# Where the second attention's first batch gets its output, projection and norm: before the expert block, or in the attention's last steps

## The edit

Batch 0's output transposition, division, transposition back, projection, residual sum and layer norm move from the start of `experts` into `attention1`. TensorE does its parts in steps 57 to 62, in the place of the two unread products; VectorE does the rest, the copy of the transposed context (`cxT`) included, which ScalarE made before. After its last product TensorE runs 14 unread ones. `experts` starts with `turn_x3(0)`, which no longer waits. The class `Norm` moves out of `experts` unchanged. Batches 1 to 3 stay where they were.

```diff
 class Plan1:
+        self.TAIL = 4 * self.G - self.LEAD // 2
...
 attention1, TensorE:
+            def turn_o(t):
+                if t >= 2:
+                    pe.wait_ge(cx, t - 1)
+                for w in range(W):
+                    mm = pe.transpose(PS[:, t % 2, w * P:(w + 1) * P], M.o[:, w, t * P:(t + 1) * P], M.ident[:])
+                mm.then_inc(oT, 1)
+
+            def turn_cx(t):
+                pe.wait_ge(cx, t + 1)
+                if t:
+                    pe.wait_ge(cxT_c, t)
+                pe.transpose(PS[:, 2, 0:P], M.cx[t % 2][:], M.ident[:]).then_inc(cxT, 1)
+
+            def project_cx(t):
+                pe.wait_ge(cxT_c, t + 1)
+                if t:
+                    pe.wait_ge(x3, t)
+                pe.matmul(PS[:, 3, 0:D], M.cxT[t % 2][:], M.Wo1[:], start=True, stop=True).then_inc(y, 1)
...
                         pe.wait_ge(freed, len(A.order))
-                        warm(2, 0)
+                        if k - A.TAIL < TPB:
+                            turn_o(k - A.TAIL)
+                        if 0 <= k - A.TAIL - 1 < TPB:
+                            turn_cx(k - A.TAIL - 1)
+                        if 0 <= k - A.TAIL - 2 < TPB:
+                            project_cx(k - A.TAIL - 2)
                     score_t(k + 1, 3)
                 product(k)
+            warm(14, 0)
...
 attention1, VectorE:
+            link = Links(dve, own)
+            norm = Norm(nc, M, link, 0)
+            dve.wait_ge(doubled, 3)
+            for t in range(TPB + 2):
+                if t < TPB:
+                    dve.wait_ge(oT, t + 1)
+                    if t >= 2:
+                        dve.wait_ge(cxT, t - 1)
+                    heads = PS[:, t % 2, :].rearrange("p (h e) -> p h e", e=32)
+                    link(nc.vector.reciprocal(M.rden[:, t % 2, :], heads[:, :, DH1]))
+                    nc.vector.tensor_tensor(M.cx[t % 2][:].rearrange("p (h e) -> p h e", e=DH1), heads[:, :, 0:DH1],
+                                            spread(M.rden[:, t % 2, :], DH1), ALU.mult).then_inc(cx, 1)
+                if 1 <= t <= TPB:
+                    dve.wait_ge(cxT, t)
+                    if t >= 3:
+                        dve.wait_ge(y, t - 2)
+                    nc.vector.tensor_copy(M.cxT[(t - 1) % 2][:], PS[:, 2, 0:P]).then_inc(cxT_c, 1)
+                if t >= 2:
+                    dve.wait_ge(y, t - 1)
+                    nc.vector.tensor_tensor(M.x[:, t - 2, :], M.x[:, t - 2, :], PS[:, 3, 0:D], ALU.add).then_inc(x3, 1)
+            dve.wait_ge(x3, TPB)
+            norm.statistics(lambda t: M.x[:, t, :])
+            norm.guess()
+            norm.step()
+            norm.step()
+            norm.scale(lambda t: M.x[:, t, :], lambda t: M.x[:, t, :], x3)
...
 experts, TensorE:
             def turn_x3(b):
-                pe.wait_ge(x3, b + 1)
+                if b:
+                    pe.wait_ge(x3, b)
...
-            turn_o(0)
-            for t in range(TPB + 1):
-                if t + 1 < TPB:
-                    turn_o(t + 1)
-                if t:
-                    project_cx(t - 1)
-                if t < TPB:
-                    turn_cx(t)
             turn_x3(0)
             route(0)
...
 experts, ScalarE:
-            for t in range(TPB):
-                take_cxT(t)
             take_x3T(0)
             high_x3T(0)
...
 experts, VectorE:
             link(nc.vector.memset(M.comb[:], 1.0 / WSCALE))
-            divide(0)
-            for t in range(TPB):
-                if t + 1 < TPB:
-                    divide(t + 1)
-                add(t)
-            dve.wait_ge(y_added, TPB)
-            before.statistics(x_of(0))
-            before.guess()
-            before.step()
-            before.step()
-            before.scale(x_of(0), x_of(0), x3)
             take_lo(0)
```

More of the change, by code:

```diff
@@ L445, in _, with __init__, statistics, step @@
             dve.wait_ge(prep, 7)
+class Norm:
+    def __init__(self, nc, M, link, at):
+        tiles = slice(at, at + TPB)
+        self.nc, self.link = nc, link
+        self.stats, self.mv = M.stats[:, tiles, :], M.mv[:, tiles, :]
+        self.v, self.r, self.u = M.std[:, tiles], M.rstd[:, tiles], M.std[:, at + TPB:at + 2 * TPB]
+    def statistics(self, src):
+        for t in range(TPB):
+            ins = self.nc.vector.bn_stats(self.stats[:, t, :], src(t))
+        self.link(ins)
+    def step(self):
+        nc, link = self.nc, self.link
+        link(nc.vector.scalar_tensor_tensor(out=self.u, in0=self.r, scalar=-0.5, in1=self.v, op0=ALU.mult, op1=ALU.mult))
+        link(nc.vector.tensor_tensor(self.u, self.u, self.r, ALU.mult))
+        link(nc.vector.scalar_tensor_tensor(out=self.r, in0=self.u, scalar=1.5, in1=self.r, op0=ALU.add, op1=ALU.mult))
+    def guess(self):
+        nc, link = self.nc, self.link
+        for t in range(TPB):
+            ins = nc.vector.bn_aggr(self.mv[:, t, :], self.stats[:, t, :])
+        link(ins)
+        link(nc.vector.tensor_scalar(self.v, self.mv[:, :, 1], EPS_LN, None, ALU.add))
+        link(nc.vector.tensor_scalar(self.r.bitcast(mybir.dt.int32), self.v.bitcast(mybir.dt.int32), -0.5, 1597463007.0,
+                                     ALU.mult, ALU.add))
+        self.step()
+    def scale(self, out, src, done):
+        for t in range(TPB):
+            ins = self.nc.vector.tensor_scalar(out(t), src(t), self.mv[:, t, 0:1], self.r[:, t:t + 1],
+                                               ALU.subtract, ALU.mult)
+        ins.then_inc(done, 1)
 class Plan1:
@@ L515, in attention1 @@
         doubled = sem("doubled")
+        oT = sem("oT")
+        cx = sem("cx")
+        cxT = sem("cxT")
+        cxT_c = sem("cxT_c")
+        y = sem("y")
+        x3 = sem("x3")
+        own = sem("own")
         block = ctx.enter_context(nc.Block())
@@ L612, in _ @@
             nc.gpsimd.tensor_tensor(M.x[:], M.x[:], M.bo[:].rearrange("p (o d) -> p o d", o=1).broadcast_to([P, NT, D]),
-                                    ALU.add)
+                                    ALU.add).then_inc(doubled, 1)
             take_v(3)
@@ L1439, in tile @@
         return i if r == 0 and 0 <= i < TPB else None
[L1441 to L1451, removed]
 def experts(nc, M):
@@ L1458, in experts @@
     NF, U, N = A.NF, A.U, A.N
-    I32 = mybir.dt.int32
     ctx = ExitStack()
@@ L1497, in turn_o @@
             def turn_o(t):
-                last = t - 2 if t < TPB else t - 1
-                if last >= 0:
-                    pe.wait_ge(cx, last + 1)
+                if t:
+                    pe.wait_ge(cx, t)
                 for g in range(4):
-                    mm = pe.transpose(PS[:, A.turned_bank(t), g * P:(g + 1) * P], M.o[:, g, t * P:(t + 1) * P], M.ident[:])
+                    mm = pe.transpose(PS[:, 5, g * P:(g + 1) * P], M.o[:, g, S + t * P:S + (t + 1) * P], M.ident[:])
                 mm.then_inc(oT, 1)
@@ L1506, in turn_cx @@
                 pe.wait_ge(cx, t + 1)
[L1507 to L1513, removed]
+                if t:
+                    pe.wait_ge(cxT_c, t)
+                pe.wait_ge(lsub, t // TPB + 1)
+                pe.transpose(PS[:, 6, 0:P], M.cx[t % 2][:], M.ident[:]).then_inc(cxT, 1)
             def project_cx(t):
                 pe.wait_ge(cxT_c, t + 1)
[L1517 to L1523, removed]
+                if t:
+                    pe.wait_ge(y_added, t)
+                pe.wait_ge(x3T_l, t // TPB + 1)
+                pe.matmul(PS[:, 7, 0:D], M.cxT[t % 2][:], M.Wo1[:], start=True, stop=True).then_inc(y, 1)
             def turn_x3(b):
-                pe.wait_ge(x3, b + 1)
+                if b:
+                    pe.wait_ge(x3, b)
                 for t in range(TPB):
@@ L1588, in _ @@
                     if A.tile(u, 0) is not None:
-                        turn_o(TPB * b + A.tile(u, 0))
+                        turn_o(TPB * (b - 1) + A.tile(u, 0))
                     if A.tile(u, 3) is not None:
-                        turn_cx(TPB * b + A.tile(u, 3))
+                        turn_cx(TPB * (b - 1) + A.tile(u, 3))
                     if A.tile(u, 6) is not None:
-                        project_cx(TPB * b + A.tile(u, 6))
+                        project_cx(TPB * (b - 1) + A.tile(u, 6))
                     if u == 25:
@@ L1604, in take_cxT @@
                     act.wait_ge(y, t - 1)
-                nc.scalar.activation(M.cxT[t % 2][:], PS[:, A.back_bank(t), 0:P], ACT.Copy).then_inc(cxT_c, 1)
+                nc.scalar.activation(M.cxT[t % 2][:], PS[:, 6, 0:P], ACT.Copy).then_inc(cxT_c, 1)
             def take_x3T(b):
@@ L1637, in _ @@
                     if A.tile(u, 7) is not None:
-                        take_cxT(TPB * b + A.tile(u, 7))
+                        take_cxT(TPB * (b - 1) + A.tile(u, 7))
                     if u == 29:
@@ L1662, in divide @@
                     dve.wait_ge(cxT, t - 1)
-                heads = PS[:, A.turned_bank(t), :].rearrange("p (h e) -> p h e", e=32)
+                heads = PS[:, 5, :].rearrange("p (h e) -> p h e", e=32)
```

(16 more changed lines are left out.)

## The program it belongs to

```python
def _L1_attn_ref(X, W_in, b_in, W_out, b_out, gamma, beta):
    ...
    attn = jax.nn.softmax(scores, axis=-1)
    ctx = jnp.einsum('bhqk,bhkd->bhqd', attn, v)
    ctx = ctx.transpose(0, 2, 1, 3).reshape(b, s, d)
    return ctx @ W_out + b_out + X

x = _layernorm(x + _L1_attn_ref(x, ...), axis=-1)

def _L1_ffn_ref(x, router_w, w_fc, w_proj, shared_fc, shared_proj):
    logits = flat @ router_w.T
    ...                                  # top 2 of 8 experts, weights combine
    for e in range(E):
        out = out + _mlp(flat, w_fc[e], w_proj[e]) * combine[:, e:e + 1]
    out = out + _mlp(flat, shared_fc, shared_proj)

x = _layernorm(x + _L1_ffn_ref(x, ...), axis=-1)
```

## Where the time went without the edit

| what | us |
|---|---|
| median of 3 executions (905.71 to 920.15) | 906.39 |
| profiled execution | 902.0 |
| its span | 900.2 |
| TensorE, VectorE, ScalarE, GpSimd busy in the span | 739.3, 759.6, 669.1, 178.6 |
| VectorE busy between 640 and 650 us (the attention's last steps) | 0.00 |
| TensorE busy between 660 and 665 us (the norm in the expert block) | 0.16 |
| one `turn_cx` transposition | 0.27 to 0.33 |

### One profiled run, no edit

How to read it: one execution, slowest core, us unless ns; L and a number is a source line. 1 busy time by engine, 2 the same in 40 slices (tenths; PEclk the granted TensorE clock), 3 DMA queues, 4 the chain that set the end, 5 groups by cost and what they waited for, 6 DMA issues and landing times. The chain is left out here.

```text
span 900.2 us, 14754 instructions
## 1 busy us (share of the span) xinstructions
PE 739.3 (82%) x5016; PEld 347.8 (39%) x5016; DVE 759.6 (84%) x1489; ACT 669.1 (74%) x1420; POOL 178.6 (20%) x206
## 2 busy tenths in 40 slices
PE   6689889989987677632378999999969999999995
PEld 2333333343333233212233111111236667666664
DVE  5999999999999866477757999999348899899986
ACT  3899999998899533623055888898838888878784
POOL 0000000000000000000009627000004555555463
PEclk9899999989899899955579999999979999999998
DMA  4111121111140230260001000100000000000000
GB/s 157 47 59 36 36 71 36 36 58 49 35 144 1 73 80 0 72 211 0 1 20 51 2 7 30 36 2 2 1 0 2 2 2 14 2 2 12 2 13 13
DMA packets 34091, 31.93 MB, mean 35 GB/s; under 512 B 4896, under 2 KB 29728, under 8 KB 34016
## 3 DMA queue, kind: packets, MB, share of 16 engines
q1 hardware_dynamic: 33872, 30.85, 10.6%
q10 hardware_dynamic: 144, 0.13, 0.0%
HBM read 14.13 MB, written 1.05 MB: 17 GB/s over the span
## 5 line engine op out<-in xcount | busy, mean ns | idle before, releaser
L783 DVE TENSOR_REDUCE neg_max<-PS 128x2 f32<-128x1024 f32 x128 | 149.8, 1220 | 13.4 <-PE PS L630 12.0
L373 DVE TENSOR_REDUCE neg_max<-PS 128x2 f32<-128x1024 f32 x128 | 155.8, 1218 | 4.6 <-PE PS L231 4.2
L1653 POOL CAST exp_ring<-exp_ring 128x512 f16<-128x512 f32 x144 | 115.6, 804 | 198.1 <-ACT exp_ring L1632 197.9
L738 ACT ACTIVATE exp_ring<-PS 128x512 f32<-128x512 f32 x256 | 137.4, 601 | 17.7 <-PE PS L662 17.3
L1791 DVE TENSOR_TENSOR exp_ring<-exp_ring 128x512 f16<-128x512 f32 x144 | 105.0, 746 | 13.6 <-POOL exp_ring L1653 5.2
L1562 PE MATMUL PS<-w_high,exp_ring 128*128 128x128 f16 x576 | 103.9, 219 | 12.2 <-DVE exp_ring L1791 11.3
L1627 ACT ACTIVATE exp_ring<-PS 128x512 f32<-128x512 f32 x144 | 85.8, 596 | 33.1 <-PE PS L1550 28.6
L240 PE MATMUL PS<-ident,exp_ring 128*128 128x128 f32 x512 | 85.1, 291 | 26.2 <-ACT turned L315 25.4
L1565 PE MATMUL PS<-w_high,exp_ring 128*128 128x128 f16 x576 | 103.7, 219 | 0.0
L1564 PE MATMUL PS<-w_low,exp_ring 128*128 128x128 f16 x576 | 103.7, 219 | 0.0
L240 PEld LDWEIGHTS PS<-ident,exp_ring 128*128 128x128 f32 x512 | 57.5, 145 | 109.6 <-issue 68.9
(11 more groups left out here) (283 smaller groups left out, 1329.3 us busy)
## 6 DMA issues: line engine op xcount, KB each, us to landing
q_stack<-qk_parts SPq DMA_DIRECT2D x57, 128.0 KB, 2.4
k_stack<-qk_parts SPq DMA_DIRECT2D x57, 128.0 KB, 2.3
qk_parts<-in_piwT SPq DMA_DIRECT2D x1, 2048.0 KB, 9.1
w_stage<-in_fcT SPq DMA_DIRECT2D x8, 256.0 KB, 4.2
w_stage<-in_prT SPq DMA_DIRECT2D x8, 256.0 KB, 3.3
x_transposed<-in_xT SPq DMA_DIRECT2D x4, 256.0 KB, 4.9
V<-in_patT SPq DMA_DIRECT2D x1, 512.0 KB, 5.2
spread<-in_spread SPq DMA_DIRECT2D x1, 512.0 KB, 5.8
```

Source lines behind the costliest of these rows:

```text
L373: nc.vector.tensor_reduce(M.nm0[:, n % 4, :], PS[:, bank:bank + 2, :], AX.X, ALU.max, negate=True)\
L738: nc.scalar.activation(M.Pr[:, n % RING, :], PS[:, 4 + n % 3, :], ACT.Exp, scale=A.scale).then_inc(exp_done, 1)
L783: nc.vector.tensor_reduce(cols, PS[:, bank:bank + 2, :], AX.X, ALU.max, negate=True).then_inc(freed, 1)
L1653: nc.gpsimd.tensor_copy(M.hh[n % A.Q], M.sq[n % A.SB]).then_inc(hi_done, 1)
```

## Expected

Bound taken: a serial chain between attention's products and the first expert activation. Of 11.6 us removed, 1.6, 3.2 and 0.3 return, leaving 6.5; the clock's 1.7 makes 8.2 us, forecast 898.2 us, range 894.5 to 902.5.

## Measured

Run time went down by 1.1%.

The changed kernel takes 896.61 us (median of 4 executions, 895.59 to 898.00) against 907.24 us for the kernel before, measured beside it (4 executions, among them the three of the table ahead). The ratio is 0.9892, with a 95% interval from 0.9862 to 0.9922. So the change is about 10 us faster: 10.6 by the two medians, 9.8 by the ratio, 7.1 to 12.5 by its interval. Medians here count all executions; ratios leave out those in which the chip ran in a slower state.

What follows compares the result with a forecast made beforehand.

Steps and rivals of the forecast that it cites:

- 11.6 us leave the chain: Between attention's last product and the transposition of normed tokens: 11.6 us of serial work moves under the attention's last steps.
- 1.6 of tail: Attention steps 58 to 61: a back transposition and a projection on top of four output transpositions cost an estimated 1.6 us.
- 3.2 of closing products: At the attention's end: 14 unread products, about 0.22 us each after the first, hold TensorE for about 3.2 us.
- 0.3 of block change: From the attention's block to the experts' block: the change takes about 0.3 us.
- the clock adds 1.7: Transposition of normed tokens to first expert activation: TensorE, kept busy, stays at 2.4 GHz; 5.0 us shrink to about 3.3.
- Nothing behind the change gives the gain back: Expert stage: the chain delays all later expert work, so what leaves it should come off the end.
- The norm is hidden: At the attention's end: the 4.7 us norm starts near 652.7 us and should just fit below the closing unread products.
- way to the other side: Tail: TensorE's queue stalls on VectorE, starves ScalarE; steps stretch over 1.5 us each, about 908 us; slower by over 2%: 0.02.

## Afterwards

### Why the prediction was right

The main cause of the measured gain is that a serial chain left the gap between two stages. In the kernel before, 11.59 us passed between the attention's last product and the transposition of the normed tokens; in the changed one 3.42 us pass. The expert stage behind it is as long as before (230.01 and 229.88 us from its first activation), so the whole shift comes off the end. The forecast was 898.2 us (894.5 to 902.5), 8.2 us less than before: 11.6 us leave the chain, 1.6 of tail, 3.2 of closing products and 0.3 of block change come back, and the clock adds 1.7. Measured were 896.61 us, and 9.31 us in the traces up to the first expert activation. The mechanism was right; the one term that was far off is the tail. Point by point:

- **Nothing behind the change gives the gain back.** Forecast, and shown by the unchanged 230 us.
- **The norm is hidden.** It was forecast to start near 652.7 us (15.2 from the last transposition of row maxima), to last 4.7 and to end just under the closing products. It started 14.0 us from that mark, lasted 4.6 and ended 0.94 us before the closing products. Put back alone, it cost 4.93 us until the transposition, and with the clock 6.40 us of the 9.31.
- **The closing products hold TensorE for 3.2 us.** Measured: 3.19. The change of blocks, forecast at 0.3, took 0.31 (659.97 to 660.28).
- **The clock gives back 1.7 us.** Measured 1.46: the stretch from the transposition to the first activation fell from 5.00 to 3.54 us. With 22 unread products under the norm of the kernel before, and nothing moved, it fell to 3.50. With the norm put back it was 5.01 again, after 5.24 us in which TensorE waited. The Trainium skill, "TensorE: Matmul & The Clock Gate", section "HAM oscillation — how this bites in real kernels", describes the same pattern, work that runs at the half clock after the engine had to wait for data. This trace agrees: the clock was 1.00 ahead of the wait and still in its 5 us window, and 0.51 in the window behind it.
- **The tail grows by 1.6 us. This term was mis-sized: it grew by 0.32 us** (16.08 to 16.40 us from the last transposition of row maxima to the end of the last product). The forecast laid a back transposition and a projection on top of the four output transpositions in each of the attention's steps 58 to 61 (steps count from 0 to 63) and gave TensorE's loop there little slack. It shows no working for the 1.6; spread over its four steps that is 0.40 us each, and this price was about right. In step 59 of the changed kernel the four output transpositions start at 645.87, the back transposition at 646.36, the projection at 646.47 and the next score tile at 646.79: 0.49, 0.11 and 0.32 us of queue, so the two pieces on top take 0.43. (Their recorded lengths, 0.27 and 0.39, are longer, because they overlap.) The Trainium skill, "TensorE: Matmul & The Clock Gate", sections "Single matmul latency" and "Back-to-back issue gap", keeps these two apart for bf16: a long latency for one matmul, a much shorter spacing in a stream. The trace shows the same for the f32 back transposition (0.27 us long, 0.11 us to the next start). What failed is the rest of that term: only steps 59 and 60 carry all three pieces, since step 58 has no projection yet and step 61 no output transpositions any more, and there was more slack than assumed, so that the waits that the steps already had took in a part or all of what was added.

These lines show that wait, at the fourth score tile: step 59 of the kernel before, then steps 58 and 59 of the changed kernel (weight load PEld, its idle time before it in brackets):

```profile
643.48 0.09 PEld L662 LDWEIGHTS PS<-q_stack,k_stack 32*128 32x128 f16 x1 [0.49 <-ACT exp_ring L738]
...
644.08 0.09 PEld L709 LDWEIGHTS PS<-q_stack,k_stack 32*128 32x128 f16 x1 [0.22 <-ACT exp_ring L811]
...
646.78 0.09 PEld L709 LDWEIGHTS PS<-q_stack,k_stack 32*128 32x128 f16 x1
```

In step 59 of the kernel before the two unread products start at 642.88. At 0.22 us each (the spacing of the closing products) they are through at 643.32, an estimate; the tile starts at 643.48, when ScalarE's exponential releases it, so 0.16 us were free. The three pieces of the changed kernel take 0.92 us in place of those 0.44, 0.48 more; less the 0.16 that is 0.32, and the step grew by 0.31 (2.70 against 2.39). In step 58 the tile still waits for the exponential and the step is as long as before (2.39). Step 60 has the same three pieces as step 59 and costs nothing either (2.56 in both): ScalarE takes out a group's output in it, and the weight load of the product, which had been idle for 0.40 us until then, is now idle for 0.23. Step 61 is 0.05 us shorter. When the four output transpositions were done twice, 0.44 us more in each of four steps, these steps grew by 0.30 to 0.43 us and the tail by 1.32 (the step behind them gave 0.20 back). So little room was left: in step 58, which grew by 0.38, about 0.06 of the 0.22 us that its weight load was idle.

With the measured tail and clock in place of the forecast ones, the sum is 8.2 + 1.28 - 0.24 = 9.24 us; the traces gave 9.31. The forecast's way to the other side, steps stretched by over 1.5 us each because TensorE stalls on VectorE, did not come: no step grew by more than 0.31, and TensorE never waited for VectorE between steps 58 and 62.

By the run with the norm put back alone, the gain splits so: 4.93 us from the norm, about 1.5 from the clock, and 2.91 from the transpositions, divisions and projections. Those took 6.92 us between the last product and the norm (653.60 to 660.52 in the kernel before). With the norm put back alone, 3.70 us were left there, for the closing products and the change of blocks, and the tail was 0.31 us longer: 6.92 - 3.70 - 0.31 = 2.91.

That split is not the only one. It leaves the closing products in place and so charges their 3.1 us wholly to the transpositions. Without them the next block could start about 0.98 us after the last product, as in the kernel before (653.60 to 654.58), and not 3.43, so the norm, put back, would start about 2.45 us earlier. By that estimate the transposition of the normed tokens would start 22.3 us from the last transposition of row maxima: 5.4 us sooner than in the kernel before, by the transpositions, divisions and projections, and 3.4 later than without closing products and with the norm moved (18.89), by the norm. No run put the norm back without the closing products, so which of the two is the larger part is not shown.

The closing products themselves earned nothing. Without them the block ended 0.93 us earlier, the stretch up to the first expert activation took 0.62 more at the lower clock (4.16 against 3.54), and the end came 0.15 us sooner.

### What to carry to other kernels

Look between two busy stages for a serial chain that engines idle through; if its inputs are ready early, its pieces fit into the stage before, and what stands behind shifts as a whole. Price a piece put into a busy TensorE queue by the distance to the next start and not by its recorded length, count the steps that really carry it, and charge only what goes beyond the wait that a step already has. Unread products that keep the clock up are worth what the low clock would cost right behind them (here 0.6 of 1.5 us), less the time by which they themselves delay the stage.

### What the runs showed that was not expected

The granted clock can stay at its lower level while TensorE is busy. In the profiled execution of the kernel that does its output transpositions twice, the windows ahead of the change read as follows:

```profile
490.00:495.00 5.00, 3.83 (x20) 1.57 (x19) 2.55 (x3) 3.50 (x7) 4.78 (x5) 1.00 0.24 80
495.00:500.00 5.00, 4.50 (x22) 0.73 (x19) 3.49 (x3) 3.34 (x7) 4.78 (x6) 0.67 0.00 0
500.00:505.00 5.00, 4.75 (x23) 0.67 (x22) 3.26 (x4) 3.04 (x7) 4.78 (x5) 0.50 0.00 1
...
530.00:535.00 5.00, 4.55 (x24) 0.66 (x23) 3.05 (x4) 2.82 (x6) 0.00 (x0) 0.58 0.00 1
535.00:540.00 5.00, 4.85 (x33) 1.03 (x33) 4.95 (x5) 4.36 (x9) 0.00 (x0) 1.00 0.00 0
```

From about 497 to 534 us the clock is 0.50 with TensorE at 4.75 of 5 us, though the other five profiles show 1.00 from 500 to 550. The mark stands at 652.21 us there and between 637.52 and 642.38 in the others. The work right ahead of the fall does not explain it: from 488.44 to 496.49 us the groups of TensorE instructions in the timeline start at the same distances from each other as in the changed kernel's (489.52 to 497.57, 1.08 us later throughout), and there the clock stays at 1.00. What began and what ended the stretch stays open. Such a stretch shifts the span of a single execution, but not the distances from a mark behind it.
